# A graph layer's adj product: from a hi/lo split in fp32r to plain fp32 on two 64-column PE tiles

### What is the reference?

```python
# x [5000, 64], adj [5000, 5000], num_neighbors [5000], fc_w [64, 128], fc_b [64], all fp32
h = jnp.maximum(_layernorm(x, axis=-1), 0.0)          # eps 1e-5
neighbors = adj @ h
neighbors = neighbors / (num_neighbors[:, None] + 1e-7)
out = jnp.concatenate([h, neighbors], axis=-1) @ fc_w.T + fc_b
return x + jax.nn.relu(out)
```

### What does the change do?

The adj product is one plain fp32 product for each block of 128 rows and 512 columns, with h itself (64 columns) as weight. Two products of neighbouring 512-column pieces go to two 64-column tiles of the array and to the two halves (partitions 0 to 63 and 64 to 127) of one PSUM bank. One lane holds four consecutive rows of adj, and a load brings 512 rows of a group, 4 MB, into one of four buffers (in the last group two rows a lane, and one in its last block). The rows aren't permuted at launch any more. Sums are multiplied with the reciprocal neighbour count, spread over the partitions by small products, as they leave PSUM; self part, bias and neighbour part are then accumulated in one PSUM bank, and VectorE does relu and the sum with x in one instruction for each piece. h is transposed two blocks at a time. ScalarE also issues the stores. Normalising x is unchanged but for buffers and the order in which h is written; it is done in two parts ahead of the rest of VectorE's work. `h_of` gives the place of a block in h, `sides` the two pieces of a bank.

```diff
+LANES = 128
+BLOCK = 512
+RUN = BLOCK // LANES
+HALF = 64
+SLOTS = 4
+STEP = 4
+P = 1
+GROUPS = [(0, 2048, 0), (2048, 2048, 2), (4096, 904, 4)]
...
+    WIDE = max(g[1] for g in GROUPS)
+        first, w, b0 = GROUPS[g]
+        return range(b0, b0 + -(-w // (2 * BLOCK)))
+    def sides(g, b):
+        first, w, _ = GROUPS[g]
+        c = b * 2 * BLOCK - first
+        return [(0, c, min(BLOCK, w - c)), (1, c + BLOCK, min(BLOCK, w - c - BLOCK))]
+    LOADS = []
+    for g in range(G):
+        for m in range(FULL + 1):
+            n = RUN if m < FULL else TAIL_RUN
+            step = STEP if g < G - 1 else (2 if m < FULL else 1)
+            LOADS += [(g, m, i, min(n, i + step)) for i in range(0, n, step)]
...
+    REM_AFTER = [load_of(0, 16), load_of(1, 4), load_of(2, 2)]
+    PREPARE_AFTER = {load_of(0, 12 + RUN * b): b for b in range(BANKS)}
+    SELF_AFTER = {load_of(1, 0): 0, load_of(1, 12): 1, load_of(2, 4): 2, load_of(2, 12): 3, load_of(2, 20): 4}
+    NEIGHBOR_AFTER = {load_of(1, 4): 0, load_of(1, 16): 1, load_of(2, 8): 2, load_of(2, 16): 3}
+    PARTS = [(0, 2 * RUN), (2 * RUN, TILES)]
+    LN_OPS = 9
...
+        raw = [sb(f"raw{s}", [LANES, STEP * WIDE]) for s in range(SLOTS)]
...
+        acc = [ctx.enter_context(nc.psum_tensor(f"acc{b}", [LANES, BLOCK], F32)) for b in range(BANKS)]
+        turned = ctx.enter_context(nc.psum_tensor("turned", [LANES, BLOCK], F32))
+        y = [ctx.enter_context(nc.psum_tensor(f"y{s}", [LANES, BLOCK], F32)) for s in range(2)]
...
+        def h_of(t):
+            b, s, i = t // (2 * RUN), t // RUN % 2, t % RUN
+            return 2 * RUN * b + 2 * i + s
+        def runs(v, r):
+            return v.rearrange("(p i) f -> p (i f)", i=r)
...
+            def load(n):
+                g, m, i0, i1 = LOADS[n]
+                w = GROUPS[g][1]
+                if n >= SLOTS:
+                    sp.wait_ge(load_used, n - SLOTS + 1)
+                r = RUN if m < FULL else TAIL_RUN
+                rows = runs(adj_groups[g][m * BLOCK:m * BLOCK + r * LANES, 0:w], r)
+                sp.dma_start(raw[n % SLOTS][:, 0:(i1 - i0) * w], rows[:, i0 * w:i1 * w]).then_inc(loaded[n % SLOTS], 16)
...
+            for m in range(2):
+                sp.dma_start(x_sb[:, RUN * m:RUN * (m + 1), :].rearrange("p t f -> p (t f)"),
+                             runs(x[m * BLOCK:(m + 1) * BLOCK, :], RUN)).then_inc(x_loaded[0], 16)
+            load(0)
+            sp.dma_start(x_sb[:, RUN * 2:RUN * FULL, :].rearrange("p (m i) f -> p m (i f)", i=RUN),
+                         x[2 * BLOCK:TAIL0, :].rearrange("(m p i) f -> p m (i f)", p=LANES, i=RUN)
+                         ).then_inc(x_loaded[1], 16)
+            sp.dma_start(x_sb[:, RUN * FULL:CH, :].rearrange("p t f -> p (t f)"),
+                         runs(x[TAIL0:REM0, :], TAIL_RUN)).then_inc(x_loaded[1], 16)
+            sp.dma_start(x_sb[0:REM, CH, :], x[REM0:N, :]).then_inc(x_loaded[1], 16)
+            load(1)
...
+            load_rem(0)
+            for n in range(2, len(LOADS)):
+                load(n)
+                if n in (FIRST_LOAD[1] - 2, FIRST_LOAD[2] - 2):
+                    load_rem(LOADS[n][0] + 1)
...
-            def high(g):
-                w = cols(g)[1]
-                def step(c, n, q, s):
-                    if plain(n, s):
-                        return
-                    act.wait_ge(raw_loaded[s], 16 * q + 16)
-                    free = half_slot_free(n, s)
-                    if not isinstance(free, int) or free > 0:
-                        act.wait_ge(pe_done, free)
-                    nc.scalar.activation(hi[half_slot(s)][:, 0:w], raw[s][:, 0:w], ACT.Copy).then_inc(hi_done, 1)
-                return step
...
+            def copy_turned(b):
+                act.wait_ge(turned_done, b + 1)
+                nc.scalar.activation(ht[:, b, :], turned[:], ACT.Copy).then_inc(turned_copied, 1)
+            def copy_spread(b):
+                act.wait_ge(spread_done, b + 1)
+                nc.scalar.activation(rnn_bc[:, b, :], y[b % 2][:], ACT.Copy).then_inc(spread_copied, 1)
+            for b in range(BANKS):
+                copy_turned(b)
+                copy_spread(b)
...
-            def low(g):
-                w = cols(g)[1]
-                def step(c, n, q, s):
-                    if plain(n, s):
-                        return
-                    dve.wait_ge(hi_done, split_index(q, s) + 1)
-                    i = half_slot(s)
-                    nc.vector.tensor_tensor(lo[i][:, 0:w], raw[s][:, 0:w], hi[i][:, 0:w].bitcast(F32),
-                                            ALU.subtract).then_inc(lo_done, 1)
-                return step
...
+                from_ = out_sb[:, t0:t1, :].rearrange("p (b s i) f -> p s b i f", s=2, i=RUN)
+                to = h_sb[:, t0:t1, :].rearrange("p (b i s) f -> p s b i f", s=2, i=RUN)
+                for s in range(2):
+                    nc.vector.tensor_scalar(to[:, s, :, :, :], from_[:, s, :, :, :], 0.0, None,
+                                            ALU.max).then_inc(ln_dve, 1)
...
+            def scale(g, b):
+                dve.wait_ge(load_used, (FIRST_LOAD + [len(LOADS)])[g + 1])
+                dve.wait_ge(spread_copied, b + 1)
+                if b >= 2:
+                    dve.wait_ge(y_done, b - 1)
+                nc.vector.tensor_tensor(sums[b % 2][:], acc[b][:], rnn_bc[:, b, :], ALU.mult).then_inc(scaled, 1)
+            def finish(b):
+                dve.wait_ge(y_done, b + 1)
+                for s in range(2):
+                    t0 = 2 * RUN * b + RUN * s
+                    last = nc.vector.scalar_tensor_tensor(out_sb[:, t0:t0 + RUN, :], y[s][:, 0:RUN * F].rearrange("p (i f) -> p i f", f=F), 0.0,
+                                                          x_sb[:, t0:t0 + RUN, :], ALU.max, ALU.add)
+                last.then_inc(out_ready, 1)
+                for b in banks(g):
+                    scale(g, b)
+                for b in banks(g):
+                    finish(b)
...
+            def multiply(n):
+                g, m, i0, i1 = LOADS[n]
+                w = GROUPS[g][1]
+                pe.wait_ge(loaded[n % SLOTS], 16 * (n // SLOTS) + 16)
+                for i in range(i0, i1):
+                    t = m * RUN + i
+                    c = (i - i0) * w
+                    for b in banks(g):
+                        for s, c0, width in sides(g, b):
+                            last = nc.tensor.matmul(acc[b][s * HALF:(s + 1) * HALF, 0:width], h_sb[:, h_of(t), :],
+                                                    raw[n % SLOTS][:, c + c0:c + c0 + width],
+                                                    start=t == 0, stop=t == CH - 1,
+                                                    tile_position=(0, s * HALF))
+                last.then_inc(load_used, 1)
+            def turn(b):
+                if b:
+                    pe.wait_ge(turned_copied, b)
+                for i in range(RUN):
+                    t = 2 * (RUN * b + i)
+                    last = nc.tensor.transpose(turned[:, i * LANES:(i + 1) * LANES],
+                                               h_sb[:, t:t + 2, :].rearrange("p s f -> p (s f)"), ident[:])
+                last.then_inc(turned_done, 1)
+            def spread(b):
+                if b >= 2:
+                    pe.wait_ge(spread_copied, b - 1)
+                for s in range(2):
+                    m = 2 * b + s
+                    last = nc.tensor.matmul(y[b % 2][s * HALF:(s + 1) * HALF, :], pick[:, m, :], rnn[:],
+                                            start=True, stop=True, tile_position=(0, s * HALF))
+                last.then_inc(spread_done, 1)
+            def self_part(b):
+                if b:
+                    pe.wait_ge(out_ready, b)
+                    pe.wait_ge(spread_copied, BANKS)
+                for s in range(2):
+                    nc.tensor.matmul(y[s][:, 0:RUN * F], ones[:], bias_run[:].rearrange("a i f -> a (i f)"),
+                                     start=True, stop=False)
+                for i in range(RUN):
+                    for s in range(2):
+                        k = slice(s * HALF, (s + 1) * HALF)
+                        nc.tensor.matmul(y[s][:, i * F:(i + 1) * F], ht[k, b, i * LANES:(i + 1) * LANES], w_self[k, :],
+                                         start=False, stop=False)
+            def lanes(m, i):
+                if m < FULL:
+                    return slice(i, BLOCK, RUN)
+                return slice(i, TAIL_RUN * LANES, TAIL_RUN) if i < TAIL_RUN else slice(TAIL_RUN * LANES, BLOCK)
+            def neighbor_part(b):
+                pe.wait_ge(scaled, b + 1)
+                for i in range(RUN):
+                    for s in range(2):
+                        k = slice(s * HALF, (s + 1) * HALF)
+                        last = nc.tensor.matmul(y[s][:, i * F:(i + 1) * F], sums[b % 2][k, lanes(2 * b + s, i)],
+                                                w_nbr[k, :], start=False, stop=i == RUN - 1)
```

(242 more changed lines are left out.)

216 lines of the change are left out of this document (47 added, 169 removed).

### What does the profiler show before the change?

How to read it: one execution, slowest core, us unless ns; L and a number is a source line. 1 busy time by engine, 2 the same in 40 slices (tenths; PEclk the granted TensorE clock), 3 DMA queues, 4 the chain that set the end, 5 groups by cost and what they waited for, 6 DMA issues and landing times.

```text
span 276.8 us, 3392 instructions
## 1 busy us (share of the span) xinstructions
PE 252.8 (91%) x1000; PEld 170.4 (62%) x1000; DVE 216.7 (78%) x150; ACT 168.4 (61%) x124; POOL 115.6 (42%) x124
## 2 busy tenths in 40 slices
PE   0499899999998898999999999999999899999994
PEld 0245556766666565588668868666675577645552
DVE  6879995798969599676935876979986879868674
ACT  3155938567587475896516845957675675667550
POOL 1200696683934335133101341349393533634700
PEclk9999989999999999999979999999999999999998
DMA  7999999999999999999998929999999979899961
GB/s 263 425 425 351 424 423 423 400 423 427 419 421 421 425 419 421 423 387 419 420 411 309 386 75 427 380 353 416 429 423 372 399 266 315 298 397 379 361 260 33
DMA packets 18203, 102.75 MB, mean 371 GB/s; under 512 B 2426, under 2 KB 2682, under 8 KB 8194
## 3 DMA queue, kind: packets, MB, share of 16 engines
q1 hardware_dynamic: 18178, 102.64, 93.0%
q10 hardware_dynamic: 16, 0.00, 0.0%
HBM read 101.35 MB, written 1.28 MB: 371 GB/s over the span
## 4 chain that ended last, share of the span: by engine, by line
PE 34%; DMA 30%; DVE 22%; ACT 8%; issue 3%; SPq 1%; ACTq 0%; DVEq 0%
DMA raw<-adj_group 30%; DVE lo L380 14%; PE bank L541 9%; PE bank L537 7%; PE bank L546 6%; ACT hi L308 6%; PE bank L525 3%; PE bank L498 3%; PE bank L516 3%; PE bank L488 2%; DVE h_sb L400 1%; DVE h_sb L416 1%; DVE var L406 1%; DVE h_parts L424 1%; DVE mean L396 1%
## 5 line engine op out<-in xcount | busy, mean ns | idle before, releaser
L380 DVE TENSOR_TENSOR lo<-raw,hi 128x2048 fp32r<-128x2048 f32 (+1 forms) x97 | 182.6, 1907 | 48.8 <-ACT hi L308 48.4
L308 ACT ACTIVATE hi<-raw 128x2048 fp32r<-128x2048 f32 (+1 forms) x97 | 152.3, 1590 | 76.7 <-DMA raw<-adj_group 42.4
L278 POOL CAST w_split<-h_parts 128x128 fp32r (+1 forms) x97 | 99.2, 1035 | 90.8 <-PE bank L541 85.5
L541 PE MATMUL bank<-lo,w_split 128*128 128x512 f32 x322 | 94.1, 406 | 8.7 <-DVE lo L380 8.3
L537 PE MATMUL bank<-hi,w_split 128*128 128x512 f32 x322 | 96.1, 413 | 0.0
L541 PEld LDWEIGHTS bank<-lo,w_split 128*128 128x128 f32 x322 | 57.2, 190 | 37.0 <-DVE lo L380 27.6
L546 PE MATMUL bank<-raw,w_plain 128*128 128x512 f32 (+1 forms) x136 | 62.9, 606 | 10.6 <-POOL w_plain L281 10.6
L537 PEld LDWEIGHTS bank<-hi,w_split 128*128 128x128 f32 x322 | 60.3, 192 | 18.6 <-issue 5.7
L546 PEld LDWEIGHTS bank<-raw,w_plain 128*128 128x128 f32 x136 | 26.2, 197 | 37.6 <-issue 26.1
L281 POOL COPY w_plain<-h_sb 128x64 f32<-128x64 f32 (+1 forms) x20 | 14.1, 709 | 42.6 <-PE bank L546 33.7
L332 ACT ACTIVATE ht<-bank 64x512 f32<-64x512 f32 x10 | 5.4, 585 | 9.4 <-PE bank L488 9.4
(11 more groups left out here) (31 smaller groups left out, 41.4 us busy)
## 6 DMA issues: line engine op xcount, KB each, us to landing
raw<-adj_group SPq DMA_DIRECT2D x78, 1024.0 KB, 11.2
raw<-adj_group SPq DMA_DIRECT2D x39, 452.0 KB, 5.5
out<-self_sb SPq DMA_DIRECT2D x2, 512.0 KB, 10.6
x_sb<-x SPq DMA_DIRECT2D x1, 992.0 KB
x_sb<-x SPq DMA_DIRECT2D x1, 256.0 KB, 3.0
adj_rem<-adj_group SPq DMA_DIRECT2D x2, 64.0 KB
out<-self_sb SPq DMA_DIRECT2D x1, 128.0 KB, 1.7
out<-self_sb SPq DMA_DIRECT2D x1, 96.0 KB, 1.8
```

Of the source, the lines that this page charges most:

```text
L278: nc.gpsimd.tensor_copy(w_split[s][:].rearrange("p (a b f) -> p a b f", a=1, b=2), h_parts[:, bass.ds(c, 1), :, :]).then_inc(staged, 1)
L308: nc.scalar.activation(hi[half_slot(s)][:, 0:w], raw[s][:, 0:w], ACT.Copy).then_inc(hi_done, 1)
L380: nc.vector.tensor_tensor(lo[i][:, 0:w], raw[s][:, 0:w], hi[i][:, 0:w].bitcast(F32), ALU.subtract).then_inc(lo_done, 1)
L541: last = nc.tensor.matmul(psum[b][:, 0:w], w_split[s][:], lo[i][:, c0:c0 + w], start=False, stop=end)
```

### How long did it take before?

| | us |
|---|---|
| timed runs, median of 3 | 278.56 (277.3 to 279.09) |
| profiled execution, span from first to last instruction | 276.8 |

### Did it help?

Change in run time: -4.3%.

| | before | changed |
|---|---|---|
| median, us | 278.75 (277.3 to 279.09, 4 runs) | 266.27 (265.31 to 267.51, 4 runs) |
| ratio to before | | 0.9573, 95% interval 0.9508 to 0.9639 |
| span of the profiled execution, us | 276.8 | 263.5 (this execution: 265.31) |
| TensorE busy, us | 252.8 | 220.4 |
| VectorE / ScalarE / GpSimd busy, us | 216.7 / 168.4 / 115.6 | 27.2 / 10.4 / 0.7 |

The kernel is 12.5 us faster. 253 us had been forecast, a gain of 25.6 us.

A forecast was written before the change was run, and what follows sets the result against it. The prediction took the adj stream to bound the kernel, TensorE falling to or below it: 2.5 us head + 243 us stream + 6.5 us tail + 1 us between span and timed median gave 253 us, range 247 to 268.

The forecast's parts named there:

- The two tiles run at once: In the adj products, the two 64-column tiles were expected to overlap, perhaps not perfectly: 165 us in place of 330 us.
- strongest rival: In the adj products, column tiles don't run at once: TensorE needs 330 us, kernel about 349 us; slower given 0.12.
- The stream runs without gaps where TensorE has room: In the adj stream, with TensorE at or below it, the gaps go: about 422 GB/s, where the mean was 371.
- Large buffers close the gaps: In the adj loads, fourfold buffers of 4 MB keep three loads queued, so the gaps go.
- the load queue's 111.9 us of waits for the subtract: In the kernel before, loads waited 111.9 us over 64 loads for the split's subtract, lowering the stream's mean to 371 GB/s.
- TensorE stays below the stream, so the stream sets the end: Over the whole kernel, TensorE falls to or below the stream, whose 102.6 MB take 243 us.
- 165 us of products: On TensorE, 39 blocks of 5000 columns take 165 us if the two 64-column tiles run side by side.
- 243 us of stream: Over the whole kernel, transfers of 102.6 MB at about 422 GB/s take 243 us.
- the forecast's 245.5: At the stream's end: some 2.5 us before the first bytes, then 243 us of stream.
- 1.69 ns a column: In the adj products, one plain fp32 product per 128 rows, from four instructions over 904 columns in 1.53 us.
- Four buffers keep three loads queued: In the load queue, the fourfold buffers of 4 MB keep three loads queued, about 30 us to fill.
- Head and tail: Around the stream: 2.5 us before the first bytes, 6.5 us of tail, 1 us between span and timed median.

### Why was the prediction right in direction and wrong in size?

The forecast was 253 us, from 278.56; measured were 266.27 us, against 278.75 on the same chips. The main cause of the gain is the product itself: without the split and with two 64-column tiles at once, TensorE needs 7.1 us for 4 MB that take some 9.8 us to arrive, so in the two wide groups the stream no longer waits for engines. The main cause of the missing half is that this doesn't hold in the last, narrow group. There TensorE is the limit: it starts 5.3 us behind the stream and has 46.2 us of work against 42.5 us of stream.

1. **The two tiles run at once (right).** 32 passes of a 4 MB load took 7.09 us; with all products of one tile issued ahead of those of the other they took 12.29 us, and the kernel 314.35 us (one run) against 277.13 before. That is the case that the forecast named as its strongest rival, at 349 us, though the tiles still met a little in this run. The Trainium skill, page "TensorEngine Tiling (Array Packing)", section "Theoretical Speedup", gives up to 2x where a dimension is 64 or less. The trace agrees: two passes of 512 columns in 0.43 us, where the kernel before had one in as much time. The Trainium skill, page "TensorE: Matmul & The Clock Gate", Part 3, says that matmuls start and end in program order. For the starts on two tiles the trace of the run with the tiles apart shows otherwise: in the last group the first pass of the second tile starts 0.01 us behind the first of the first tile, ahead of three passes that stand before it in the program.

2. **The stream runs without gaps where TensorE has room (right).** From 40 to 200 us it held 428 GB/s (426 and 429 in the two halves), against 419 and 367 before; 422 had been assumed.

3. **Large buffers close the gaps (wrong as a reason).** With seven buffers of 1 MB, the stock of the kernel before, the new kernel took 262.91 us, 3.4 us less than with four of 4 MB. The forecast took the load queue's 111.9 us of waits for the subtract as the cause of the gaps; but in the changed kernel that queue waits 221.0 us for products and the stream has no gaps in the wide groups. A wait of the queue costs nothing as long as enough loads are on the way.

4. **TensorE stays below the stream, so the stream sets the end (the step that failed).** The forecast compared 165 us of products with 243 us of stream over the whole kernel and put TensorE's other work, the self and neighbour parts, at nothing. In the last group neither holds. The stream had brought the wide groups at 202.6 us and needed 42.5 us more for the last group's 18 MB (at 425 GB/s): 245.1 us, close to the forecast's 245.5. TensorE had then 3 MB of the second group to multiply in one go (5.3 us), and after that 34.9 us of the last group's products and 11.3 us of side work, which with 3.1 us of waits and small gaps ends at 257.3 us. From 205 to 240 us it was busy for 35.00 of 35 us, and the stream fell to 323 GB/s, because a buffer comes free only when its products are done. With the self part of two banks and three quarters of their neighbour part left out (7.0 us of TensorE's time) the kernel took 260.77 us, 5.5 us less. The products too were taken too low: the forecast's 1.69 ns a column, halved, are 29.8 us for the last group, but its 904 columns lie as 512 on one tile and 392 on the other, and a pair takes as long as its longer half. With halves of 452 the 34.9 us would be some 30.8 (an estimate, 452/512 of it; not run).

5. **Four buffers keep three loads queued (wrong in the last group).** There a buffer holds 0.9 MB of its 4 MB, so that three loads are 2.7 MB, 6.4 us of stream, not 12 MB. When TensorE stayed 5 us on a large load, the queue ran dry (187 GB/s from 205 to 210 us), and behind 244 us TensorE waited five times for a load, 2.5 us in all. With sixteen buffers of 1 MB the stream held 422 GB/s in the last group and the kernel took 263.06 us, 3.2 us less; TensorE then worked nearly without a break up to the end of the products, 6 us after the last bytes. It entered the last group no sooner (208.6 us against 208.0), as the wide groups' bytes came later. With the sixteen buffers and the side work left out together it took 259.8 us.

6. **Head and tail (nearly right).** By 200 us the changed kernel had moved 84.0 MB (389 GB/s over the first 40 us and 428 after), where the forecast's 2.5 us of head and 422 GB/s give 83.3: up to there it was ahead. The sum put the last bytes at 245.5 us; in the profiled execution they came at about 255.7. Then came 1.6 us of products that lag behind the last bytes, which the sum did not have, 6.2 us of tail (6.5 had been assumed), and 1.8 us between span and time, where 1 had been assumed: 265.3 us, the time of that execution. So of the 12.3 us by which 253 us is below it, 10 are the late end of the stream, and all of that arose after 200 us.

What stays open: leaving side work out gave 5.5 us, sixteen buffers 3.2, the two together 6.5, and how these 6.5 us divide is not shown. The loads of 1 MB also had a price: 376 against 389 GB/s over the first 40 us and 420 against 428 over the next 160, so that with the two together the stream was 1.8 MB, some 4 us, behind the changed kernel's at 200 us. That hides part of what they are worth in the last group. Whether there the number of buffers counts or the size of the last wide load, no run shows: seven buffers changed both, like sixteen. Small loads in the last group alone, behind wide loads of 4 MB, weren't tried. Nor does a run separate the product from the rewritten finishing work in the gain over the kernel before.

### What carries over to other kernels?

Compare engine and stream stage by stage, with all that the engine does in that stage: TensorE waited 38.9 us for loads over the span and was still the limit in the last 50 us. Count a stock of buffers in the bytes that they hold in the stage at hand, and look where deferred work (epilogues of earlier groups) falls, above all behind the last wide stage. Deal products to two column tiles in short turns: turns of one or two products overlapped fully here, turns of eight hardly. Give both tiles the same width, as the wider one sets the time of the pair. And try small buffers before large ones: seven of 1 MB beat four of 4 MB by 3.4 us here.

### What did the runs show of the hardware?

- A plain fp32 product with a 64-column weight is two passes, and passes of two tiles overlap fully when the tiles alternate by product, 7.1 us for 32 passes. They do so too with two products in a row on either tile, 3.65 us for 16 passes in either order. With eight in a row 32 passes took 12.3 us; the second tile then began when three passes of the first were still to start.
- A pass of 392 columns beside one of 512 saves nothing: 0.895 us for a block of 904 columns, against 1.77 us for one of 2048, which is two such pairs at full width.
- Loads of 4 MB in pieces of 32 KB a lane moved 426 to 429 GB/s in the wide groups, loads of 1 MB in pieces of 8 KB 416 to 422; no run changed the size of the piece alone. The Trainium skill, page "DMA: Bandwidth & Descriptors", section "Where 436 GB/s comes from", puts the fabric ceiling at SBUF's ports at 435 GB/s; the mean of 429 GB/s over 80 us fits under it, while single slices of 6.6 us of the changed kernel read up to 468.
- With 4 MB loads TensorE waits for longer at a time, and its granted clock falls. After a wait of 4.35 us, the clock over the next 3 us was 0.54 of full speed, so mostly the lower level (1.2 GHz) and not the upper (2.4 GHz), and that load took 8.65 us in place of 7.1 (stretches and timeline of the changed kernel):

```profile
112.00:115.00 3.00, 0.00 (x0) 0.00 (x0) 0.44 (x1) 0.00 (x0) 0.00 (x0) 1.00 1.02 437
115.00:118.00 3.00, 2.55 (x6) 0.77 (x8) 0.00 (x0) 0.00 (x0) 0.00 (x0) 0.54 0.96 415
```

```profile
115.45 8.65 PE L354 MATMUL acc<-raw,h_sb 128*64 128x512 f32 x32 [4.35 <-DMA raw<-adj_group]
```

With 1 MB loads the mean clock was 0.983 against 0.945, with no more TensorE work. No cost of it shows in this trace: the DMA engines stayed busy from 40 to 200 us, TensorE was waiting for loads again before the last group (0.95 us at 202 us), and from 205 to 240 us the clock was 1.00.
